# Result rows gathered by chunks of 128 tokens, with each unit's result stored from ScalarE's DMA queue

**Profiler page.** One profiled execution on the slowest core, in us unless ns is written; L12 is line 12 of the kernel. 1 busy time (PEld: TensorE's weight loads), 2 busy tenths in 40 slices (PEclk: granted clock), 3 DMA queues, 4 the chain that ended last, 5 costly groups with the idle time before them and its releaser, 6 DMA issues.

```text
span 297.5 us, 5778 instructions
## 1 busy us (share of the span) xinstructions
PE 216.0 (73%) x1846; PEld 176.0 (59%) x1846; DVE 201.8 (68%) x456; ACT 141.1 (47%) x262; POOL 168.5 (57%) x208
## 2 busy tenths in 40 slices
PE   0279019979998899898955799284998988799500
PEld 0235007968887789788922686163786877677300
DVE  7795794677988946797999887943444544426823
ACT  1675443424354266227349834131476767646400
POOL 4898047452297449234874757760076776737730
PEclk9999656999999579979997559958699999979965
DMA  6999800223233011900381677374679888997557
GB/s 160 392 175 149 280 1 2 64 115 108 52 132 102 9 30 26 180 9 2 90 161 53 188 190 175 123 304 73 107 140 178 148 188 200 255 177 208 169 162 241
DMA packets 74221, 41.06 MB, mean 138 GB/s; under 512 B 59085, under 2 KB 67662, under 8 KB 73936
## 3 DMA queue, kind: packets, MB, share of 16 engines
q1 hardware_dynamic: 70160, 30.14, 46.2%
q0 software_dynamic: 4032, 10.55, 11.1%
HBM read 15.45 MB, written 14.73 MB: 101 GB/s over the span
## 4 chain that ended last, share of the span: by engine, by line
PE 20%; SPq 16%; DVE 14%; issue 12%; POOL 8%; DMA 5%; ACT 1%; POOLq 1%; DVEq 0%
SPq L392 9%; PE bank L717 6%; POOL xs L608 5%; PE bank L706 4%; SPq L394 3%; SPq L389 3%; POOL ys L635 3%; DMA qT<-ys 2%; DMA meta<-xs 2%; PE bank L694 1%; PE bank L692 1%; PE bank L696 1%; DVE state L1263 1%; DVE st L1329 1%; PE bank L731 1%
## 5 line engine op out<-in xcount | busy, mean ns | idle before, releaser
L635 POOL DMA_INDIRECT ys<-heads,meta x46 | 48.3, 1051 | 38.6 <-DMA meta<-xs 22.3
L1522 DVE TENSOR_TENSOR vaug<-vaug 128x512 f32<-128x512 f32 x23 | 15.9, 693 | 39.0 <-ACT vaug L1123 36.6
L864 PE MATMUL bank<-qT,w_hi 128*128 128x256 bf16 x184 | 34.5, 290 | 10.2 <-DMA meta<-xs 10.1
L717 PE MATMUL bank<-vaug,heads 128*128 128x33 f32 x256 | 34.6, 282 | 7.5 <-DVE h_sum L1287 7.5
L717 PEld LDWEIGHTS bank<-vaug,heads 128*128 128x128 f32 x256 | 33.0, 202 | 8.5 <-issue 8.4
L985 ACT ACTIVATE heads<-bank 128x512 f32<-128x512 f32 x32 | 19.0, 593 | 38.3 <-PE bank L696 38.3
L1251 DVE SCALAR_TENSOR_TENSOR heads<-bank,heads 128x512 f32<-128x512 f32 x32 | 22.0, 688 | 21.8 <-PE bank L706 14.1
L706 PE MATMUL bank<-q_pad,kT 128*128 128x128 bf16 x384 | 29.2, 230 | 0.0
L706 PEld LDWEIGHTS bank<-q_pad,kT 128*128 128x128 bf16 x384 | 26.5, 104 | 4.5 <-issue 1.1
L1123 ACT ACTIVATE vaug<-bank 128x512 f32<-128x512 f32 x23 | 13.7, 597 | 32.4 <-PE bank L864 30.9
L531 POOL TENSOR_TENSOR w_lo<-w_stage,w_hi 128x1024 bf16<-128x1024 f32 x9 | 19.2, 2139 | 15.0 <-ACT w_hi L990 15.0
(11 more groups left out here) (249 smaller groups left out, 550.8 us busy)
## 6 DMA issues: line engine op xcount, KB each, us to landing
w_stage<-experts SPq DMA_DIRECT2D x9, 512.0 KB, 4.7
x_all<-x SPq DMA_DIRECT2D x4, 512.0 KB, 7.8
w_hi<-ctxT SPq DMA_DIRECT2D x4, 512.0 KB, 8.2
vaug<-ctx SPq DMA_DIRECT2D x16, 128.0 KB, 3.9
q_pad<-qT SPq DMA_DIRECT2D x32, 64.0 KB, 2.0
kT<-ys SPq DMA_DIRECT2D x4, 512.0 KB, 4.9
out<-x_all SPq DMA_DIRECT2D x8, 256.0 KB, 5.5
img<-img SPq DMA_DIRECT2D x2, 512.0 KB, 4.0
```

Source lines behind the costliest of these rows:

```text
L635: g.indirect_dma_start(out=ys, out_offset=bass.IndirectOffsetOnAxis(ap=meta[:, u, j, 0:1].bitcast(U32), axis=0), in_=y_sb[:, u % YB, j, :] ...
L717: last = mm(bank[4 + c // 2][:, at:at + DV], p_sb[:, j % PS, c * P:(c + 1) * P], vaug[:, b, c, j, :], start=True, stop=True)
L864: last = mm(bank[u % 2][:, h * UNIT:(h + 1) * UNIT], w[:, e, 0, k, h * P:(h + 1) * P], xu[:, u % XB, part, k, :], start=(k == 0 and m == 0 ...
L1522: v.tensor_tensor(unit_sq[:, u % 2], unit_z[:, u % 2], unit_z[:, u % 2], ALU.mult).then_inc(u_sq, 1)
```

**Old kernel.**

| what | value |
|---|---|
| runs | 301.69 us median (298.36 to 305.24) |
| the profiled execution | 299.31 us, its span 297.5 us |
| mean granted TensorE clock | 0.864 |
| busy PE, DVE, ACT, POOL | 216.0, 201.8, 141.1, 168.5 us |
| DMA | 41.06 MB, 74221 packets, 59085 of them under 512 B |
| Sync's share of the chain that ended last | L392 9%, L394 3%, L389 3% |

**Computes.**

```python
x = x + tanh(g_xattn) * mlstm(layernorm(x), ctx, ctx)        # x: (4, 512, 256), 8 heads
xn = layernorm(x)
logits = xn @ gate_w.T                                       # 8 experts
idx = top_k(logits + lb_bias, 2)
w = sigmoid(logits[idx]);  w = w / (sum(w) + 1e-6)
moe = sum over the 2 chosen e of  w_e * (relu(xn @ w1[e].T) ** 2) @ w2[e].T
shared = (relu(xn @ cfc.T) ** 2) @ cproj.T
out = x + tanh(g_ffn) * (moe + shared)
```

**Change tried.**

- The result rows of a unit are stored as they stand into `ys` (23 units of 256 rows) by a DMA that ScalarE issues, one unit behind. GpSimd no longer scatters them: for each chunk of 128 tokens it gathers the two result rows of each token, once the units that can hold them (chunk number plus 8) are stored. VectorE multiplies them by the weights and adds, a chunk at a time, and Sync stores chunk by chunk. The work segments, and with them the order of units, go by chunks, not batches.
- Where a token's result row lies is worked out on VectorE (`returns`), with one small matmul that spreads the units' blocks over the partitions.
- `meta` and the second image of each row are gone, as are the two fill scatters. Sync writes 256 zero rows behind each expert's last row instead (`clear`).
- The router works on the rows before the normalisation, with centred router weights; VectorE scales the logits by the inverse deviation. Weights are worked out once, after the shared expert's last squares. Slots of batch 1 are placed ahead of the attention normalisation of batch 3, and the residual of batches 2 and 3 is added on VectorE. The tables of the units are built on all partitions, a unit a partition.

```diff
+ROW = 2 * D
+CHUNKS = B * C
+SEG = CHUNKS * E
+XB, YB, HB, GB = 4, 6, 4, 4
+DONE = [(2 * P * (t + 1) - E) // UNIT + E for t in range(CHUNKS)]
+ADD_LAG, OUT_LAG = 14, 17
...
+            def clear(at):
+                sp.dma_start(xs[at].rearrange("(j p) d -> p j d", p=P), blank[:].unsqueeze(1).to_broadcast([P, HALF, D]))\
+                    .then_inc(cleared, 16)
+
+            sp.wait_ge(blank_ok, 1)
+            clear(slice(E * REGION, E * REGION + UNIT))
...
+            def store(t):
+                sp.wait_ge(y_ok, t + 1)
+                sp.dma_start(out[t // C, t % C * P:(t % C + 1) * P], x_all[:, t // C, t % C]).then_inc(stored, 16)
+
+            sp.wait_ge(ends_ok, 1)
+            for e in range(E):
+                clear(bass.ds(sp.value_load(row_end[0:1, e:e + 1], min_val=0, max_val=E * REGION), UNIT))
...
-            def load_y(b):
-                for i in range(YB):
-                    sp.wait_ge(returned[i], 16 * HALF * len(range(i, DONE[b], YB)))
-                for half in range(2):
-                    at = b * S * 2 + half * S
-                    sp.dma_start(y_tok[b][:, 2 * half:2 * half + 2], ys[at:at + S].rearrange("(c p k) d -> p c k d", p=P, k=2))\
-                        .then_inc((l_x[b], l_ctx[b])[half], 16)
-
-            def store(b):
-                for half in range(2):
-                    sp.wait_ge(y_ok, 2 * b + half + 1)
-                    sp.dma_start(out[b, half * S // 2:(half + 1) * S // 2].rearrange("(c p) d -> p c d", p=P),
-                                 x_all[:, b, 2 * half:2 * half + 2]).then_inc(stored, 16)
-
-            for u in range(NU):
-                if u == DONE[0] + LATE:
-                    load_y(0)
-                if u == DONE[1] + LATE:
-                    load_y(1)
-                at = sp.value_load(block_tab[0:1, u:u + 1], min_val=0, max_val=E * BLOCKS)
-                if u >= XB:
-                    sp.wait_ge(u_up, u - XB + 1)
-                sp.dma_start_transpose(xu[:, u % XB].rearrange("p t k s -> p (t k) s"),
-                                       xs.bitcast(BF16)[bass.ds(at * UNIT, UNIT), 0:2 * D]).then_inc(l_unit[u % XB], 16)
-                sp.dma_start(meta[:, u],
-                             xs[bass.ds(at * UNIT, UNIT), D:].rearrange("(j p) d -> p j d", p=P)).then_inc(l_unit[u % XB], 16)
-
-            load_y(2)
-            store(0)
-            store(1)
-            load_y(3)
-            store(2)
-            store(3)
-            sp.wait_ge(stored, 16 * (2 * B + 1))
+            row0 = [sp.value_load(row_tab[u:u + 1, 0:1], min_val=0, max_val=E * REGION) for u in range(NU)]
+            sp.wait_ge(cleared, 16 * (E + 1))
+            sp.wait_ge(sent, 16 * 2 * C * B)
+            for v in range(CHUNKS + OUT_LAG):
+                if v < NU:
+                    if v >= XB:
+                        sp.wait_ge(u_up, v - XB + 1)
+                    sp.dma_start_transpose(xu[:, v % XB].rearrange("p t k s -> p (t k) s"),
+                                           xs.bitcast(BF16)[bass.ds(row0[v], UNIT), :]).then_inc(l_unit[v % XB], 16)
+                if v >= OUT_LAG:
+                    store(v - OUT_LAG)
+            sp.wait_ge(stored, 16 * CHUNKS)
...
             def send(b, k, c):
                 g.indirect_dma_start(
                     out=xs, out_offset=bass.IndirectOffsetOnAxis(ap=slot[:, b, k, c:c + 1].bitcast(U32), axis=0),
-                    in_=row_words(b)[:, c, k, :], in_offset=None, bounds_check=E * REGION - 1, oob_is_err=False).then_inc(sent, 16)
+                    in_=row_words(b)[:, c, :], in_offset=None).then_inc(sent, 16)
 
             for b in range(B):
-                if b == 2:
-                    name_rows(2)
-                    gp.wait_ge(g_step, 24)
                 gp.wait_ge(slot_ok, b + 1)
                 gp.wait_ge(row_hi_ok, b + 1)
                 gp.wait_ge(row_ok, b + 1)
-                for c in range(C):
-                    send(b, 0, c)
-                if b == B - 1:
-                    gp.wait_ge(fill_row_ok, 1)
-                    for i in range(PASSES):
-                        g.indirect_dma_start(
-                            out=xs, out_offset=bass.IndirectOffsetOnAxis(ap=fill_row[:, i:i + 1].bitcast(U32), axis=0),
-                            in_=fill_words, in_offset=None).then_inc(sent, 16)
-                gp.wait_ge(copied[b], 16)
-                for c in range(C):
-                    send(b, 1, c)
-
-            for u in range(NU):
-                gp.wait_ge(l_unit[u % XB], 32 * (u // XB + 1))
-                gp.wait_ge(u_y, u + 1)
-                for j in range(HALF):
+                for k in range(2):
+                    for c in range(C):
+                        send(b, k, c)
+
+            gp.wait_ge(slot_y_ok, 1)
+            for t in range(CHUNKS):
+                for i in range(YB):
+                    gp.wait_ge(y_out[i], 16 * len(range(i, DONE[t], YB)))
+                if t >= GB:
+                    gp.wait_ge(y_ok, t - GB + 1)
+                for k in range(2):
                     g.indirect_dma_start(
-                        out=ys, out_offset=bass.IndirectOffsetOnAxis(ap=meta[:, u, j, 0:1].bitcast(U32), axis=0),
-                        in_=y_sb[:, u % YB, j, :], in_offset=None, bounds_check=2 * T - 1, oob_is_err=False)\
-                        .then_inc(returned[u % YB], 16)
+                        out=y_tok[:, t % GB, k, :], out_offset=None, in_=ys[0:DONE[t] * UNIT],
+                        in_offset=bass.IndirectOffsetOnAxis(ap=slot_y[:, t // C, k, t % C:t % C + 1].bitcast(U32), axis=0))\
+                        .then_inc(gathered[t % GB], 16)
...
+                    pe.wait_ge(l_bias, 32)
+                    for k in range(KC):
+                        mm(bank[7][:, SUMS:SUMS + E], vaug[:, 0, 0, 0, DH:DV].to_broadcast([P, P]), route[:, k, :],
+                           start=(k == 0), stop=(k == KC - 1))
...
-                pe.wait_ge(xn_ok, b + 1)
+                pe.wait_ge(x1_ok, 2 * (b + 1))
...
+            up(0)
+            pe.wait_ge(pos_free, 2)
             router(2)
+            up(1)
+            places(2)
             transpose_x(3, (2, 3))
-            places(2)
             pe.wait_ge(pos_free, 2)
             router(3)
+            up(2)
+            places(3)
...
+                if u == 2:
+                    pe.wait_ge(diag_ok, 1)
+                    pe.wait_ge(acc_ok, 3)
+                    mm(bank[2][:, 0:NU], turn[0:NU, 0:1].to_broadcast([NU, P]), unit_diag[:], start=True, stop=True)\
+                        .then_inc(blocks_psum, 1)
...
             def unit_y(u):
                 act.wait_ge(u_down, u + 1)
-                act.wait_ge(l_unit[u % XB], 32 * (u // XB + 1))
                 if u >= YB:
-                    act.wait_ge(returned[u % YB], 16 * HALF * (u // YB))
-                for j in range(HALF):
-                    last = s.activation(y_sb[:, u % YB, j], bank[4 + u % 2][:, j * D:(j + 1) * D], ACT.Copy,
-                                        scale=meta[:, u, j, 1:2])
-                last.then_inc(u_y, 1)
+                    act.wait_ge(y_out[u % YB], 16 * (u // YB))
+                s.activation(y_sb[:, u % YB].rearrange("p j d -> p (j d)"), bank[4 + u % 2][:], ACT.Copy).then_inc(u_y, 1)
+
+            def store_y(u):
+                act.wait_ge(u_y, u + 1)
+                s.dma_start(ys[u * UNIT:(u + 1) * UNIT].rearrange("(j p) d -> p j d", p=P), y_sb[:, u % YB]).then_inc(y_out[u % YB], 16)
...
+                if u >= 3:
+                    store_y(u - 3)
                 if u >= 2:
                     unit_y(u - 2)
+            store_y(NU - 2)
             unit_y(NU - 1)
+            store_y(NU - 1)
...
+                if n == 0:
+                    v.scalar_tensor_tensor(route_c[:], bank[7][:, SUMS:SUMS + E].unsqueeze(1).to_broadcast([P, KC, E]),
+                                           -1.0 / D, route[:], ALU.mult, ALU.add).then_inc(centred_ok, 1)
...
+            def read_logits(b):
+                dve.wait_ge(logit_psum, b + 1)
+                dve.wait_ge(rsB_ok, b + 1)
+                raw = bank[6 if b == 2 else 7][:, LOGITS:LOGITS + C * E].rearrange("p (c e) -> p c e", c=C)
+                v.tensor_tensor(logits[:, b], raw, rs2[:, 1].unsqueeze(2).to_broadcast([P, C, E]), ALU.mult).then_inc(logit_ok, 1)
...
+            def place(b):
+                at = bank[6 if b == 2 else 7]
+                base = first_row[:] if b == 0 else cum[:, b - 1, C - 1, :]
+                base = base.unsqueeze(1).to_broadcast([P, C, E])
+                if b == 0:
+                    dve.wait_ge(route_const, 1)
+                dve.wait_ge(pos_psum, b + 1)
+                step(v.tensor_tensor(pos[:], at[:, PLACES:PLACES + C * E].rearrange("p (c e) -> p c e", c=C), base, ALU.add))
+                v.tensor_tensor(cum[:, b], at[:, COUNTS:COUNTS + C * E].rearrange("p (c e) -> p c e", c=C), base, ALU.add)\
+                    .then_inc(pos_free, 1)
```

(186 more changed lines are left out.)

214 lines of the change are left out of this document (52 added, 162 removed).

**Forecast.** Three stretches, each bounded differently: scatters and shared expert before the units, TensorE with full DMA engines in them, late scatters after. 301.7 - 8.5 - 18 + 2 = 277, stated as 276 us, range 266 to 287.

**Effect.** Run time went up by 1.6%.

The changed kernel takes 305.85 us (median of 10), the kernel before 302.85 us in the same runs: ratio 1.016, 95% interval 1.009 to 1.023. The profiled execution has a span of 303.5 us against 297.5.

The account below looks back on a forecast made before the run.

Parts of the forecast that it names:

- the start: Before the units: earlier slots and no fill scatters land the scatters near 188 us, shared-expert waits shrink; 8.5 us gained.
- the tail: After the last matmul: per-chunk gathers keep pace with the units, leaving 14 us of the old 32.5; 18 us gained.
- stage of the units: The 23 expert units: pace unchanged at 2.63 us each; the returns table on VectorE may cost 2 us once.
- The pace: TensorE's time per expert unit, 2.63 us over 23 units, left as it was.
- The path to a slower kernel: Unit stage: full DMA engines and 6 MB extra stores stretch units to 3.6 us, start's gain lost, 306 us; slower 0.02.

**Why the prediction was wrong.**

I forecast 276 us, with the start of the expert units 8.5 us earlier, 2 us more in their stage and the tail behind their last matmul 18 us shorter. The kernel took 305.85 us (302.85 before, ratio 1.016, interval 1.009 to 1.023). Two terms failed: the start, which came 12.6 us later, 11.0 of it for 23 register loads on Sync whose cost I had put at nothing, and the tail, which I had read off the wrong row. The terms of the profiled spans, as differences from the kernel before in us (the last column's execution was the slowest of its four, 295.12 us):

| term | forecast | changed kernel | changed kernel, row numbers loaded in the loop |
|---|---|---|---|
| start of unit 0 | -8.5 | +12.6 | +1.6 |
| stage of the units | +2 | -5.1 | -5.4 |
| tail | -18 | -1.5 | -0.3 |
| sum | -24.5 | +6.0 | -4.1 |

**The main cause: Sync loads all 23 units' rows into registers before it issues the first transposing load.** The loads stand 0.59 us apart, from 200.5 to 213.4 us, while every scatter is done and TensorE idles 14.3 us for unit 0. Unit 0 starts at 218.0 us, not 205.4. With each load moved into the loop, beside its transposing load, the changed kernel took 293.43 us beside 299.57 of the kernel before (ratio 0.972), and unit 0 started at 207.0. With the kernel before's own loads put first in the same way, that kernel went from 299.57 to 306.9 us. The list thus explains why the changed kernel is the slower one. It does not explain the whole miss: without it the kernel still took 17 us more than the forecast, which is the tail and the rest of the start, less the shorter stage. The list was in the diff; I costed the arithmetic of the tables on VectorE and nothing of how the table gets into Sync's registers. The Trainium skill, page "Runtime: NRT & Kernel Launch", section "Instruction fetch mechanics", says that a TENSOR_LOAD, which the page describes for registers loaded from HBM, takes about 200 ns per register even in bulk. The loads here read a table in SBUF and measure 0.27 us each, and it is the list of 23, with register operations behind each, that makes 13 us.

**The start would not have been 8.5 us earlier either.** I took the scatters of token rows for one unbroken chain on GpSimd that begins with batch 1's slots, so that earlier slots there would carry through to the end: the last batch's slots near 174 us, the last scatter landed near 188. Batch 1's slots came at 156.7 us (159.4 before, 150 assumed), but the last batch's at 183.2, later than before (180.7), and its rows were ready to scatter at 185.4. GpSimd stood still for what VectorE had not yet done: 3.2 us for batch 1's slots, then 3.4 and 4.5 us for the rows of batches 2 and 3. VectorE had the residual of batch 3, its statistics, the inverse root and the raw logits ahead of them, and TensorE the transposes, the router and part of the shared expert. The last scatter was issued at 195.5 us against 198.1, and those 2.6 us are the two fill scatters that are gone. Eight blocks of zero rows, each with a register load ahead of it, took Sync from 189.9 to 200.5 us. I had expected 6 us of TensorE's waits in the shared expert to go, out of 6.4 and 6.9; these are one gap, seen by its matmuls and by its weight loads. It waited 5.4 us there for VectorE's squares where it had waited 6.7, and ended the shared expert near 203.5 us (202.1 before). So even with the 23 loads gone unit 0 started at 207.0 us, 1.6 later than before; by then it was the last block of zero rows, landed near 202.9 us, that Sync waited for, and TensorE waited 3.0 us for the load behind it.

**The tail of the kernel before was mis-read.** I had the time behind the last matmul shrink from 32.5 to 14 us. I took the last TensorE piece in the chain of waits (262.8 us, 2.2 long) for the last matmul. The chain only shows what released the next step; it had left TensorE for GpSimd's scatters. The row of TensorE's down-projection line says that the last matmul started at 279.6 us, so the tail was 17.9 us. My own estimate for the new tail, 14 us, was near the 16.4 measured; the gain of 18 us shrinks to 1.5 because the term it was taken from was wrong. The estimate rested on gathers that keep pace with the units. They did not quite: when the last result store had landed, at 291.7 us, five were still to be issued, where I had counted two. By the same mis-read row the stage seemed filled by TensorE's 60.4 us of work (23 units at 2.63); from first to last matmul it takes 74.2 us.

**The pace.** I left it alone but for 2 us. The stage fell from 74.2 to 69.1 us. With the loads in the loop in both kernels it is 74.2 us before and 68.8 in the changed kernel; with the loads first in both, 68.7 and 69.1. So the change does shorten the stage, by 5.4 us, but the kernel before gets the same from having its loads first, and the two do not add. Behind unit 0, TensorE waited 7.1 us for its units before, and 1.5 to 2.8 us in the three others. Which part of the change did it, no run separates. In the changed kernel with the loads in the loop, leaving out one of each chunk's two gathers took the stage from 68.8 to 64.1 us and the tail from 17.6 to 11.2, in all 293.43 to 282.38 us (2.6 us of it ahead of the units, where the gathers have no part). The tail was GpSimd's row of gathers: the last was issued 11.1 us after the last matmul with both, 5.2 with one.

**The path to a slower kernel.** I named DMA engines that stretch the units to 3.6 us each, for 306 us. The total came out so by luck, the mechanism did not: from first to last matmul a unit took 3.0 us, less than before (3.2). Nor were the 6 MB of result stores extra traffic: the scatters had written the same rows, and the DMA engines moved 40.68 MB in all, 41.06 before.

What stays open: with Sync issuing all 23 transposing loads before it waits for the first chunk's sum, and nothing else altered, the changed kernel became slower (ratio 1.046 for 1.016). Its DMA engines were full at 159 to 180 GB/s where they had moved 280 to 292; with the row numbers loaded in the loop the same move made no clear difference (0.981 for 0.972). The Trainium skill, page "DMA: Bandwidth & Descriptors", section "Queues, rings and completion order", says that a DMA engine takes turns between its queues packet by packet; a store that lands in 11.2 us beside transposing loads on another queue fits that, but no run separates the two queues. The result store on Sync's queue in place of ScalarE's wasn't run. ScalarE's 23 issues take 0.37 to 0.42 us each by the trace.

**What to carry to other kernels.**

Count the register loads of a table that steers DMAs as work of the queue that issues them: 23 ahead of the first transfer made unit 0 start 11 us later than the same 23 in the loop, with TensorE idle for 14.3 us. The price depends on what else holds the first transfer: here the zero rows and the shared expert came next. When one step in a chain of scatters is moved forward, look whether the engine ran without a gap behind it, and what the later steps wait for: here the last batch's scatters began when they had before. Take a stage's first and last instruction from the rows of its line, not from the chain of waits, before calling the rest a tail. When a wait for data is removed, ask what the same queue still has to do before its first transfer, and when the consumer would have been ready: here the shared expert kept TensorE busy to 203.5 us in any case.

**What the hardware showed that I had not expected.**

A busy share of the DMA engines near or above 1 says little of their throughput: 10 us stretches at a share of 1.04 to 1.18 moved between 159 and 292 GB/s. A load from an SBUF table to one of Sync's registers took 0.27 us at the median, and in the list of 23 one came every 0.59 us. Single ones took longer: 0.56 us in that list, 0.97 us for the first of the eight loads of where the experts' rows end.
